# Gated cross-attention: x2 of chunks 0 to 4 turned through HBM and VectorE, with a new order of the layers in a step

### What is the reference?

```python
# x, ctx: (4, 512, 512) f32; 16 heads of 32
x = x + tanh(g_xattn) * xattn(layernorm(x), ctx, ctx)
x = x + tanh(g_ffn) * (layernorm(x) @ (weight * scale_weight[:, None]).T + bias)

def xattn(q, k, v):
    Q, K, V = q @ Wq.T + bq, k @ Wk.T + bk, v @ Wv.T + bv     # split in 16 heads
    score = einsum('bshd,bsgd->bshg', Q, K)                   # heads against heads, per token
    attn = einsum('bshg,bsgd->bshd', softmax(score), V)
    return attn @ Wo.T + bo
```

### What does the change do?

For chunks 0 to 4 the normalised x2 no longer goes to TensorE: ScalarE writes it as quarters, it is stored to a scratch in HBM, loaded back, and VectorE transposes it in blocks of 32; chunks 5 to 7 are still turned by TensorE. x1 goes this way from chunk 2 on. F of a chunk comes one step later, and a step is now score, K, V, Q, F (of chunk i-2), attention, O. Layers alternate between the two pairs of banks. In a product, both terms of a high left part follow each other, and the low left part comes last.

```diff
-FIRST_BOUNCED = 3
+FIRST_BOUNCED = 2
+LAST_BOUNCED = CHUNKS - 4
...
+            def save_x2(c):
+                sp.wait_ge(n_done[1], TILES * (c + 1))
+                sp.dma_start(x2_scratch.rearrange("(t p) n -> p t n", p=P),
+                             x2_quads.rearrange("p (t n) -> p t n", t=TILES)).then_inc(x2_saved, DMA)
+            def load_x2_quads(c):
+                sp.wait_ge(x2_saved, DMA * (c + 1))
+                for q in range(QH):
+                    sp.dma_start(x2_quads[HD * q:HD * (q + 1)].rearrange("p (a x) -> p a x", x=P),
+                                 x2_scratch.rearrange("(a s) (q x) -> q s a x", s=HD, q=QH)[q]
+                                 ).then_inc(x2_moved, DMA)
...
-                terms = [(k, a, b) for a, b in ((HI, HI), (LO, HI), (HI, LO)) for k in range(KC)]
+                terms = [(k, HI, b) for k in range(KC) for b in (HI, LO)] + [(k, LO, HI) for k in range(KC)]
...
+            def last_chunk_step(i):
+                score(i)
+                o_layer(i - 1, "f", i - 3)
+                for t in range(TILES):
+                    turn_x2(i - 2, t)
+                f_layer(i - 2, "o", i - 2)
+                attend(i)
+                turn_x2(i - 1, 0)
+                f_layer(i - 1, "o", i - 1, (0,))
+                o_layer(i, "f", i - 2, (0,))
+                turn_x2(i - 1, 1)
+                o_layer(i, "f", i - 2, (1,))
+                f_layer(i - 1, "o", i - 1, (1,))
+                turn_x2(i, 0)
+                f_layer(i, "f", i - 1, (0,))
+                turn_x2(i, 1)
+                f_layer(i, "f", i - 1, (1,))
...
                 score(i)
-                k_layer(i + 1)
-                o_layer(i - 1)
-                q_layer(i + 1)
+                k_layer(i + 1, "o", i - 2)
+                v_layer(i + 1, "f", i - 3)
+                q_layer(i + 1, "k", i + 1)
+                f_layer(i - 2, "v", i + 1)
                 attend(i)
-                turn_x2(i - 1)
-                v_layer(i + 1)
-                f_layer(i - 1)
+                o_layer(i - 1, "q", i + 1)
...
+            def x2_turn(c):
+                dve.wait_ge(x2_moved, DMA * QH * (c + 1))
+                nc.vector.transpose(x2_t.rearrange("p k (a s) -> p a k s", s=HD),
+                                    x2_quads.rearrange("p (a k r) -> p a k r", k=KC, r=HD)
+                                    ).then_inc(x2_turned, TILES)
...
                 scores_turn(i)
                 softmax_a(i)
-                x1_turn(i + 1)
+                k_turn(i + 1, 0)
                 softmax_b(i)
-                k_turn(i + 1, 0)
                 k_turn(i + 1, 1)
-                spread_first(i)
-                o_residual(i - 1, 0)
                 x1_low(i + 1)
-                o_residual(i - 1, 1)
-                second_stats(i - 1, 0, 1)
-                if exists(i + 2):
-                    norm_stats(0, x_norm, i + 2)
+                attn_low(i - 1, 0)
+                attn_low(i - 1, 1)
+                v_bias(i + 1, 0)
+                x2_turn(i - 2)
+                v_bias(i + 1, 1)
+                x2_low(i - 2)
+                spread_first(i)
                 q_turn(i + 1, 0)
                 q_turn(i + 1, 1)
                 q_pads(i + 1)
-                x2_low(i - 1)
-                v_bias(i + 1, 0)
-                v_bias(i + 1, 1)
-                f_residual(i - 1, 0)
-                attn_low(i, 0)
-                f_residual(i - 1, 1)
-                attn_low(i, 1)
+                f_residual(i - 2, 0)
+                x1_turn(i + 2)
+                f_residual(i - 2, 1)
+                norm_stats(0, x_norm, i + 3)
+                o_residual(i - 1, 0)
+                o_residual(i - 1, 1)
+                second_stats(i - 1, 0, 1)
```

More of the change, by code:

```diff
@@ L137, in gated_attention_kernel @@
         attn_ps = psum("attn_ps", 2)
-        last_tile = tuple((acc[TILES + n], slice(D // 2 * n, D // 2 * (n + 1))) for n in range(2))
+        last_tile = tuple((attn_ps[:, BANK * n:BANK * n + D // 2], slice(D // 2 * n, D // 2 * (n + 1)))
+                          for n in range(2))
         biases_in, bk_made, bv_in, consts_in = sem("biases_in"), sem("bk_made"), sem("bv_in"), sem("consts_in")
@@ L235, in steps @@
         def steps(engine, step, ahead=2):
-            step(0)
-            step(1)
-            with engine.Fori(2, CHUNKS - ahead) as i:
+            for i in range(3):
+                step(i)
+            with engine.Fori(3, CHUNKS - ahead) as i:
                 step(i)
@@ L254, in final, with shared_copy, x2_by_pe, low_pair @@
             return isinstance(c, int) and c == CHUNKS - 1
-        def late_f(c):
-            return isinstance(c, int) and c == CHUNKS - 3
+        def shared_copy(c):
+            return isinstance(c, int) and c == CHUNKS - 2
         def by_pe(c):
             return isinstance(c, int) and c < FIRST_BOUNCED
-        def second(c):
-            return isinstance(c, int) and c == 2
-        def bank(layer, c, t):
[L269 to L278, removed]
+        def x2_by_pe(c):
+            return isinstance(c, int) and c > LAST_BOUNCED
+        E_PAIR = {"k": (0, 1, *range(3, CHUNKS)), "v": (1, 2), "q": range(3, CHUNKS),
+                  "f": (CHUNKS - 3,), "o": (*range(CHUNKS - 2), CHUNKS - 1)}
+        def low_pair(layer, c):
+            return c in E_PAIR[layer] if isinstance(c, int) else layer in ("k", "q", "o")
+        def bank(layer, c, t):
+            if layer == "v" and first(c):
+                return attn_ps[:, BANK * t:BANK * (t + 1)]
+            return acc[t if low_pair(layer, c) else TILES + t][:]
         def x1_bank(c, t):
-            return (score_ps[t][:], attn_ps[:, BANK * t:BANK * (t + 1)], acc[TILES + t][:])[c]
-        def x2_bank(c, t):
-            return acc[t][:] if late_f(c) else score_ps[t][:]
+            return (score_ps[t][:], attn_ps[:, BANK * t:BANK * (t + 1)])[c]
         def by_k(turned):
@@ L294, in x2_source @@
         def x2_source(c):
-            return lambda t: by_k(x2_bank(c, t))
-        def at_parts(c):
-            return x2_parts if first(c) else xa_parts
+            if x2_by_pe(c):
+                return lambda t: by_k(score_ps[t][:])
+            return lambda t: x2_t[:, :, P * t:P * (t + 1)]
         def x1_parts(c):
-            return xa_parts if isinstance(c, int) and c < FIRST_BOUNCED else x2_parts
+            return xa_parts if by_pe(c) else spare_parts
         def ctx_of(c):
@@ L427, in _ @@
                 sp.dma_start(row[:], dram.partition_broadcast(P)).then_inc(consts_in, DMA)
[L428 to L431, removed]
             def sync_step(i):
[L434 to L441, removed]
-                if exists(i + 2):
-                    load_ctx(i + 2)
-                if late_f(i - 1):
-                    load_res(i)
+                if exists(i - 1) and not final(i - 1):
+                    load_res(i - 1)
+                if exists(i - 2) and not x2_by_pe(i - 2):
+                    save_x2(i - 2)
+                    load_x2_quads(i - 2)
                 if exists(i + 2):
@@ L453, in sync_step @@
                     save_v(i + 1)
-                if exists(i - 1) and not late_f(i - 1):
-                    save_y(i - 1)
+                if exists(i + 3):
+                    load_ctx(i + 3)
+                if final(i):
+                    save_y(i - 2)
+                    load_res(i)
+                elif exists(i - 2):
+                    save_y(i - 2)
                 if exists(i + 1):
@@ L526, in turn_x1, with turn_x2, k_layer @@
                     turn(x_norm, x1_bank(c, t), x1_turned, t)
[L528 to L552, removed]
+            def turn_x2(c, t):
+                pe.wait_ge(n_done[1], TILES * c + t + 1)
+                if c == CHUNKS - 3:
+                    pe.wait_ge(s_turned, 2 * CHUNKS - 1 + t)
+                else:
+                    pe.wait_ge(x2_lo, TILES * (c - 1) + t + 1)
+                turn(x2_norm, score_ps[t], x2_turned, t)
+            def k_layer(c, prev, prev_c):
                 def high_ready(t):
@@ L679, in tensor_step @@
[L679 to L689, removed]
+                    return
+                if final(i):
+                    return last_chunk_step(i)
@@ new lines, in tensor_step @@
+                if first(i):
+                    score(0)
+                    q_layer(1, "q", 0)
+                    v_layer(1, "k", 1)
+                    return attend(0)
+                if first(i - 1):
+                    k_layer(2, "q", 1)
+                    score(1)
+                    v_layer(2, "v", 1)
+                    q_layer(2, "k", 2)
+                    attend(1)
+                    return o_layer(0, "v", 2)
+                score(i)
+                k_layer(i + 1, "o", i - 2)
@@ L731, in free @@
                 def free(t):
-                    if by_pe(c):
-                        reached(act, q_mm, 2 * c)
+                    if isinstance(c, int) and c == FIRST_BOUNCED:
```

(158 more changed lines are left out.)

195 lines of the change are left out of this document (76 added, 119 removed).

### Where does the old version spend its time?

The page is one execution under the profiler, slowest core; times in us unless marked ns, Lnnn a source line. Parts: engine busy times, 40 slices in busy tenths (PEclk is TensorE's granted clock), DMA queues, the critical chain, the costliest instruction groups (busy, mean ns, idle before and its releaser), DMA issues.

```text
span 272.0 us, 7917 instructions
## 1 busy us (share of the span) xinstructions
PE 261.9 (96%) x3124; PEld 213.7 (79%) x3124; DVE 218.3 (80%) x360; ACT 154.0 (57%) x351; POOL 102.6 (38%) x113
## 2 busy tenths in 40 slices
PE   6999998999999899999999999999999999989995
PEld 6778886888888688887888788887888878767775
DVE  2697998899829983899929996599948997798983
ACT  4566968844882559334890548625493357448310
POOL 3028721321680257321652237402573214413731
DMA  6999880440496048342474245550453420241313
GB/s 202 387 304 354 163 219 4 120 116 8 166 309 143 1 157 264 124 77 76 161 233 113 34 153 174 174 116 0 154 189 120 82 77 2 80 80 37 119 40 116
DMA packets 57830, 37.03 MB, mean 136 GB/s; under 512 B 35920, under 2 KB 45392, under 8 KB 57808
## 3 DMA queue, kind: packets, MB, share of 16 engines
q1 hardware_dynamic: 57808, 36.73, 45.6%
HBM read 25.71 MB, written 11.01 MB: 135 GB/s over the span
## 4 chain that ended last, share of the span: by engine, by line
PE 78%; DVE 11%; ACT 3%; issue 3%; DMA 2%; SPq 1%; DVEq 0%; ACTq 0%
PE acc L480 64%; PE attn_ps L640 4%; PE score_ps L614 4%; PE score_ps L518 2%; DMA late<-wv_t 2%; PE acc L508 2%; ACT late L823 2%; DVE turned L1079 1%; DVE stats L978 1%; DVE wv_parts L959 1%; DVE late L1148 1%; DVE k_t L1039 1%; DVE spread L1126 1%; SPq L396 1%; PE acc L518 1%
## 5 line engine op out<-in xcount | busy, mean ns | idle before, releaser
L480 PE MATMUL acc<-wf_parts,x_parts 128*128 128x512 f32 (+1 forms) x204 | 45.9, 379 | 0.2 <-DVE late L1155 0.2
L1328 POOL TENSOR_TENSOR rstd<-var_eps,minus_half 128x2 f32<-128x2 f32 (+1 forms) x19 | 15.1, 797 | 78.9 <-DVE var_eps L989 78.9
L480 PEld LDWEIGHTS acc<-wf_parts,x_parts 128*128 128x128 f32 x204 | 36.5, 188 | 7.6 <-ACT x_parts L721 0.6
L823 ACT ACTIVATE late<-attn_ps 32x256 f32<-32x256 f32 x108 | 40.5, 375 | 3.1 <-PE attn_ps L640 0.7
L480 PE MATMUL acc<-wo_parts,xa_parts 128*128 128x512 f32 x168 | 40.4, 392 | 0.2 <-DVE xa_parts L959 0.2
L480 PEld LDWEIGHTS acc<-wo_parts,xa_parts 128*128 128x128 f32 x168 | 31.2, 188 | 7.6 <-DVE xa_parts L959 1.1
L480 PE MATMUL acc<-wv_parts,ctx_parts 128*128 128x512 f32 x144 | 34.9, 396 | 0.0
L480 PE MATMUL acc<-wk_parts,ctx_parts 128*128 128x512 f32 x144 | 34.7, 395 | 0.0
L795 ACT ACTIVATE k_keys<-k_t,bk_keys 128x64 f32<-128x64 f32 x112 | 27.6, 341 | 12.3 <-DVE k_t L1039 12.0
L480 PEld LDWEIGHTS acc<-wk_parts,ctx_parts 128*128 128x128 f32 x144 | 26.5, 188 | 5.9
L480 PEld LDWEIGHTS acc<-wv_parts,ctx_parts 128*128 128x128 f32 x144 | 26.4, 188 | 5.4
(11 more groups left out here) (120 smaller groups left out, 447.2 us busy)
## 6 DMA issues: line engine op xcount, KB each, us to landing
x_norm<-x SPq DMA_DIRECT2D x8, 512.0 KB, 5.5
v_scratch<-v_or_norm SPq DMA_DIRECT2D x8, 512.0 KB, 3.5
v_keys<-v_scratch SPq DMA_DIRECT2D x16, 256.0 KB, 4.0
x_res<-x SPq DMA_DIRECT2D x8, 512.0 KB, 3.8
ctx_raw<-ctx_t SPq DMA_DIRECT2D x7, 512.0 KB, 4.8
out<-late SPq DMA_DIRECT2D x13, 256.0 KB, 2.0
x_scratch<-raw_spare SPq DMA_DIRECT2D x5, 512.0 KB, 3.0
raw_spare<-x_scratch SPq DMA_DIRECT2D x20, 128.0 KB, 2.8
```

The source lines that it names most:

```text
L480: last = pe.matmul(dst, left(a, k), right(b, k), start=(n == 0), stop=(n == len(terms) - 1))
L823: nc.scalar.activation(attn_rows(g, q), attn_block(g, q), ACT.Identity).then_inc(a_out, 1)
L1328: nc.gpsimd.tensor_tensor(rstd[which][:, t], var_eps[which][:, t], minus_half[:, t], ALU.pow).then_inc(n_rstd[which], count)
```

### What were the times without the change?

| | before |
|---|---|
| device time, median of three (lowest, highest) | 275.53 us (274.62, 276.86) |
| span of the profiled execution, first to last instruction | 272.0 us |
| TensorE matmul busy | 261.9 us, 96% |
| VectorE busy | 218.3 us, 80% |
| ScalarE busy | 154.0 us, 57% |
| GpSimd busy | 102.6 us, 38% |
| granted TensorE clock | 1.00 throughout |
| DMA queue's packets, share of 16 engines | 45.6% |
| TensorE idle in an early score, during its issue | 1.3 us |
| TensorE idle before the last attention, for VectorE's spread | 1.2 us |
| VectorE, STREAM_TRANSPOSE of 128x1024 (x1, from chunk 3) | 1.24 us each |
| writing x1 to HBM, reading back a quarter, issue to landing | 3.0 us, 2.8 us |

### Faster or slower?

Slower: a run takes 6.5% more time than it did.

The changed kernel takes 293.4 us (median; 291.54 to 294.33) against 275.55 us (274.62 to 276.86) of the kernel before. The ratio is 1.0655, with a 95% interval of 1.0608 to 1.0702: 17.9 us slower, where 4.1 us faster was predicted. Now and then an execution of any of these kernels takes over 1.5% longer than its fastest one; the medians here count such executions, the ratios leave them out.

A forecast was written before the change was run, and what follows sets the result against it. TensorE was taken to bound the kernel where the change acts. The sum was 275.5 - 5.1 (turns) - 2 (shorter waits) + 2.5 (end) + 0.5 (chunk 2 at the head) = 271.4 us, between 268.0 and 275.5 us.

The forecast's parts named there:

- TensorE's gain from the turns: Turns of x2 of chunks 0 to 4 and x1 of chunk 2 leave TensorE: 0.85 us each, 5.1 us for six.
- VectorE would work 27.7 us in a step, which still fits: Repeated steps: one more VectorE transpose, 1.24 us, gives 27.7 us of work in a step of about 31.6.
- Shorter waits, 2 us of gain: Waits before Q (0.8 us), in an early score (1.3) and before the last attention (most of 1.2) go; 2 of 3 counted.
- Chunk 2 goes through HBM, which may cost 0.5 us: At the head, chunk 2 goes through HBM between the first attention and its Q: possibly 0.5 us lost.
- Over four places I count 2.5 us: At the end, last F layers follow their own turns; turn (0.45 us) and ScalarE copy (0.61) stand open: 2.5 us lost.
- The named way to a slower kernel: In-order VectorE waits 1 to 2 us per step for reloaded quarters, ending near 280 us; slower by over 1%: chance 0.10.

### Why was the prediction wrong?

The main cause of the outcome: in the new order GpSimd's bias additions lie beside VectorE operations that read two operands from SBUF, and at the first steps and the last chunks work was queued behind waits it need not share; TensorE stands there, and its clock falls behind the longer waits. Cutting the additions to 2 of 512 columns (those biases left out) took 11.4 of the 17.9 us away. Three changes of order, together with x1 of chunk 2 turned by TensorE again, took 10.2 with all the computation kept. The two overlap: both together took 17.8 and brought the changed kernel to 275.65 us, 1.0002 of the kernel before (0.9969 to 1.0036). The same cut in the kernel before changed nothing (0.9998, 0.9953 to 1.0043).

Where the time went, in us, from one profiled execution of each kernel:

| kernel | start to the score of chunk 7 | from there to the end |
|---|---|---|
| before | 233.4 | 38.6 |
| changed | 241.7 | 50.9 |
| changed, additions cut | 237.7 | 43.7 |
| changed, orders mended and x1 of chunk 2 by TensorE | 234.7 | 46.4 |
| changed, both | 230.7 | 42.9 |

- **TensorE's gain from the turns, forecast as 0.85 us for each of six: the mechanism was right.** TensorE's busy time in a repeated step fell from 31.75 to 30.93 us. The steps themselves went from 31.85 us to between 31.1 and 31.7, and to 30.6 or 30.7 with the additions cut and the orders mended. The stretches of 32.4 and 32.5 us that the forecast took for repeated steps were longer than a step; its sum did not use them.
- **"VectorE would work 27.7 us in a step, which still fits": the price was wrong.** It took the old durations and asked only whether the sum fits into the step. VectorE worked 29.59 us in a step of 31.60: the low parts of x1 went from a mean of 0.68 us to 1.44, those of attention, already slowed before, from 1.28 to 1.45, where both take 0.68 alone. This is the step that failed first. In the repeated steps this made TensorE wait 0.2 to 0.8 us before F, more than half of what it gained there; in the stretches without room it became longer waits.
- **Shorter waits, 2 us of gain: right for two of three, wrong for the whole.** The 1.3 us in an early score and the 1.2 us before the last attention went. The 0.76 us before Q stood once before, at Q of chunk 3; that same Q now waited 4.96 us. New waits of 1.56 us before Q of chunk 2 and 2.50 us before its score came on top. The waits listed for TensorE add up to 23.8 us in the changed kernel, against 6.9 before.
- **"Chunk 2 goes through HBM, which may cost 0.5 us": mis-sized.** VectorE stood 2.48 us for that reload, with the rest of the softmax of chunk 1 behind it in its order. With x1 of chunk 2 turned by TensorE again the kernel took 289.44 us, 4.0 less. Nothing was counted for Q of chunk 3, whose input was ready at 89.3 us while ScalarE had ahead of the copy a normalisation that could start only at 92.5. With the copy put first the kernel took 289.91 us, 3.5 less.
- **"Over four places I count 2.5 us", for turns and copies of the last F layers that stand in the open: the gaps were right, the sum was not.** Three gaps of 0.69 us stand behind the late turns. But the end took 12.3 us longer. The residual of chunk 7 was loaded only behind the store of chunk 5's output, which made F of chunk 6 wait 3.65 us; O of chunk 6 waited 1.91 us for a low part that took 1.75 us, behind softmax work slowed too, all beside GpSimd's additions. With the load put first alone the kernel took 289.76 us. With the additions cut and the orders mended the end still took 4.3 us longer than before.
- **The clock was not in the sum.** Q of chunk 3 ran 8.35 us at a granted 0.50 and then 0.84, instead of 5.75: 2.6 us. The F tile and the turn behind the wait of 3.65 us were also slow, at 0.54 and 0.71.
- **The named way to a slower kernel, VectorE waiting 1 to 2 us in each step for the reloaded quarters, did not happen.** VectorE's only longer wait for a reload was that of x1 of chunk 2; in the repeated steps x2 was there in time. VectorE was then also late itself: with the additions cut it did wait 7.4 us in all for the five reloads of x2, and the repeated steps of TensorE still took 30.6 to 30.8 us.

The 11.4 us are not the slowness of VectorE alone: the additions are also links of chains themselves, 1.28 us right ahead of the last O residual. How the 7.2 us that the cut took from the end divide between the two is not shown. An attempt to part them, with the additions in full behind VectorE's padding of Q, brought VectorE's busy time from 244.4 to 227.6 us, so their place makes most of the slowness; a repeated step in which nothing else waited took 30.6 us. But the kernel took 306.62 us, because the x2 buffer of a chunk was then stored too late for the next. So with F a step later the additions could not simply keep their old place; whether a second x2 buffer would free it was not tried.

### What carries over to other kernels?

When a step's order changes, price each VectorE operation by what GpSimd will do beside it, not by its old mean: look at which operations have both operands in SBUF and where the additions of the other engine will then fall. A wait that a change drops may have kept two engines apart, as it did here. Read the first and the last steps as programs of their own, queue by queue: here the four repeated steps gained 1.7 us together, and the first steps lost about 10 and the end 12.3.

### What did the runs show of the hardware?

VectorE's subtraction of two SBUF operands of 128x512 took 0.68 us alone and, for the low parts of attention, a median of 1.77 us in the changed kernel; the one with an operand in PSUM stayed at 0.69. GpSimd's addition to the residual rows went from a mean of 1.34 to 1.61 us. The Trainium skill, page "SBUF — State Buffer", section "Who interferes with whom", says that a VectorE instruction with two SBUF inputs contends with a GpSimd instruction that reads SBUF, and calls the port pair that the two share an exclusive lock. The trace agrees: 1.77 us is 0.68 and most of one addition (1.27 us alone), and VectorE's bias of V, with an operand in PSUM, took its usual 0.68 us beside a running addition.

A wait of 4.96 us of TensorE cost about half as much again: the granted clock was 0.50 over the 4.2 us behind it, and 0.54 over the 4.3 us behind the wait of 3.65 us. Shorter waits did not all act alike. Waits of 1.56 and 2.50 us at the head left Q and score behind them at 5.75 and 1.58 us, but Q behind a wait of 2.57 us, in the run with the additions cut, took 7.12. Behind the 1.91 us wait in the last step the granted clock was 0.66 (250.0 to 255.0); behind a like wait of 1.92 us, in the run with the high part of x1 of chunk 3 copied first, it was 1.00.
